# Groups of four batches instead of two, matrices with four rows together, loads in order of need, stores from another queue

### What is the reference?

```python
masked_w = weight * mask[None, :, :]                     # weight (8, 256, 256), mask (256, 256)
w_bot = jnp.einsum('bg,got->bot', cond_8, masked_w)      # cond_8 (32, 8): one 256 x 256 matrix per batch
out = x + jnp.einsum('bnt,bot->bno', x, w_bot) + bias    # x (32, 256, 256), bias (256,), all fp32
```

### What does the change do?

- Work goes in 8 groups of four batches; operations on x, on the matrices and the evictions are twice as wide. The x ring has 3 places of four batches in place of 8 of two, the rings of high and low parts 3 in place of 4.
- `w_raw` holds, for each run of four rows of a matrix, the four rows of batch 0, then of batch 1, and so on, 128 runs in all. The matrices of a group are read as 128 stretches of 16 elements, and their parts are written in runs of four.
- Of the four halves of two groups ScalarE evicts three and VectorE one; the last half is shared.
- The first group, now four batches, is multiplied in plain fp32 from matrices that GpSimd copies into the place of used weights. GpSimd casts x of group 1; VectorE makes its low part.
- Loads come in another order, the first weights on SyncE's queue behind a smaller mask load; the matrix that spreads the masks is built on the core, not loaded. `cond_8` and bias come in a small load on ScalarE's queue. The masks use the third x place, results the place of the weights.
- Stores, each of half a group, are issued from GpSimd's queue.

The removed lines of the loads, the stores and the engines' loops are left out below; they stand in the kernel above.

```diff
-PAIRS = B // 2
-PAIR = 2 * N * KC
-HALF = PAIR // 2
+RUNS = KC * CHUNKS * TILES * QU
+NB = 4
+GROUPS = B // NB
+WIDE = NB * N * KC
+SLOT = WIDE // 2
 BY_SPREAD = 2
...
+XS = 3
+RS = 3
 SLOTS = 4
...
+WARM = 5
...
+        w_raw = sb("w_raw", [P, RUNS, B, RT])
+        w_hi = sb("w_hi", [P, RS, NB, KC * O], F32R)
+        w_lo = sb("w_lo", [P, RS, NB, KC * O], F32R)
...
+        masks = x_ring[:, XS - 1, :].rearrange("p (c f) -> p c f", c=CHUNKS - BY_SPREAD)
...
         def raw_slot(u, s):
             at = 2 * ((u % KC) * CHUNKS + u // KC) + s
-            return w_raw[:].rearrange("p m b -> p (m b)")[:, at * PAIR:(at + 1) * PAIR]
-        def raw_pair(i):
-            return w_raw[:, :, 2 * i:2 * i + 2].rearrange("p m b -> p b m")
+            return w_raw[:].rearrange("p m b r -> p (m b r)")[:, at * SLOT:(at + 1) * SLOT]
+        def raw_part(g, lo, hi):
+            return w_raw[:, :, NB * g + lo:NB * g + hi, :]
+        def part(w, g, lo, hi):
+            return w[:, g % RS, lo:hi].rearrange("p b (m r) -> p m b r", r=RT)
+        def w_first(h, k):
+            return weights[:, h + 1, :].rearrange("p (b k o) -> p b k o", b=NB, k=KC)[:, :, k, :]
+        def result(g, h):
+            return weights[:, (2 * g + h) % SLOTS, :]
+        def product(g, h):
+            return slots[:, (2 * g + h) % SLOTS, :]
...
-            sp.dma_start(first[:], front).then_inc(front_loaded, 16)
-            for c in range(1, CHUNKS):
+            def load_group(g):
+                sp.dma_start(x_ring[:, g % XS, :], x[g]).then_inc(x_loaded[g % XS], 16)
+            sp.dma_start(few_masks[:], few).then_inc(few_loaded, 16)
+            for h in range(2):
+                cols = slice(h * BANK, (h + 1) * BANK)
+                sp.dma_start(weights[:, 0, cols], weight[0, :, cols]).then_inc(first_loaded[h], 16)
+            sp.dma_start(weights[:, 1, :], weight[1]).then_inc(chunk_loaded[0], 16)
+            for c in range(BY_SPREAD, CHUNKS):
+                sp.dma_start(masks[:, c - BY_SPREAD, :], mask[c - BY_SPREAD]).then_inc(chunk_loaded[c - 1], 16)
                 sp.dma_start(weights[:, c, :], weight[c]).then_inc(chunk_loaded[c - 1], 16)
...
+            for g in range(XS - 1):
+                load_group(g)
+            sp.wait_ge(masked_by_pool, CHUNKS - BY_SPREAD)
+            load_group(XS - 1)
+            sp.wait_ge(products_ready, HO)
+            load_group(XS)
+            for g in range(1, GROUPS - XS):
+                sp.wait_ge(x_lo_ready, g)
+                load_group(g + XS)
...
             for c in range(BY_SPREAD, CHUNKS):
                 pool.wait_ge(chunk_loaded[c - 1], 32)
-                nc.gpsimd.tensor_tensor(weights[:, c, :], weights[:, c, :], out_ring[:, c, :],
+                nc.gpsimd.tensor_tensor(weights[:, c, :], weights[:, c, :], masks[:, c - BY_SPREAD, :],
                                         ALU.mult).then_inc(masked_by_pool, 1)
+            for h in range(HO):
+                for k in range(KC):
+                    unit = (h + 1) * CHUNKS - KC + k
+                    pool.wait_ge(raw_by_act, unit + 1)
+                    pool.wait_ge(raw_by_dve, unit + 1)
+                    at = k * RUNS // 2 + h * RUNS // 4
+                    nc.gpsimd.tensor_copy(
+                        w_first(h, k).rearrange("p b (m r) -> p m b r", r=RT),
+                        w_raw[:, at:at + RUNS // 4, 0:NB, :]).then_inc(w_first_ready, 1)
             pool.wait_ge(x_loaded[1], 16)
             nc.gpsimd.tensor_copy(x_hi[:, 1, :], x_ring[:, 1, :]).then_inc(x_hi_first, 1)
-            pool.wait_ge(x_hi_first, 1)
-            nc.gpsimd.tensor_tensor(x_lo[:, 1, :], x_ring[:, 1, :], x_hi[:, 1, :].bitcast(F32),
-                                    ALU.subtract).then_inc(x_lo_first, 1)
+            def store(g, h):
+                pool.dma_start(out[g, h], result(g, h)).then_inc(stored[(2 * g + h) % SLOTS], 16)
+            for g in range(GROUPS - 1):
+                pool.wait_ge(out0_by_act, g + 1)
+                store(g, 0)
+                if g % 2:
+                    pool.wait_ge(out1_by_act, g // 2 + 1)
+                else:
+                    pool.wait_ge(out1_by_dve, g // 2 + 1)
+                store(g, 1)
+            pool.wait_ge(out0_by_act, GROUPS)
+            store(GROUPS - 1, 0)
+            for s, done in enumerate((out1_by_act, out1_by_dve)):
+                pool.wait_ge(done, GROUPS // 2 + s)
+                cols = slice(s * BANK, (s + 1) * BANK)
+                pool.dma_start(out[GROUPS - 1, 1, :, cols], result(GROUPS - 1, 1)[:, cols]
+                               ).then_inc(stored[SLOTS - 1], 16)
+            for s in range(SLOTS):
+                pool.wait_ge(stored[s], 16 * (HO * GROUPS // SLOTS + (s == SLOTS - 1)))
...
+            def multiply_group(g):
+                pe.wait_ge(x_lo_ready, g)
+                pe.wait_ge(w_lo_ready, g + 1)
                 for h in range(HO):
-                    for b in range(2):
-                        dst = slots[:, i % SLOTS, h * HALF + b * N:h * HALF + (b + 1) * N]
+                    if g >= 2 and h == 0:
+                        pe.wait_ge(out0_by_act, g - 1)
+                    elif g >= 2 and g % 2:
+                        pe.wait_ge(out1_by_act, g // 2)
+                    elif g >= 2:
+                        pe.wait_ge(out1_by_dve, g // 2)
+                    for b in range(NB):
+                        dst = product(g, h)[:, b * N:(b + 1) * N]
                         for k in range(KC):
-                            wh, wl = (w[:, i % WS, b, k * O + h * P:k * O + (h + 1) * P] for w in (w_hi, w_lo))
-                            xh, xl = (v[:, i % TS, (k * 2 + b) * N:(k * 2 + b + 1) * N] for v in (x_hi, x_lo))
+                            wh, wl = (w[:, g % RS, b, k * O + h * P:k * O + (h + 1) * P] for w in (w_hi, w_lo))
+                            xh, xl = (v[:, g % RS, (k * NB + b) * N:(k * NB + b + 1) * N] for v in (x_hi, x_lo))
                             nc.tensor.matmul(dst, wh, xh, start=(k == 0), stop=False)
                             nc.tensor.matmul(dst, wh, xl, start=False, stop=False)
                             last = nc.tensor.matmul(dst, wl, xh, start=False, stop=(k == KC - 1))
+                        if g == GROUPS - 1 and h == 1 and b == 1:
+                            last.then_inc(last_half_ready, 1)
                     last.then_inc(products_ready, 1)
...
+            pe.wait_ge(raw_by_act, UNITS - 1)
+            pe.wait_ge(raw_by_dve, UNITS - 1)
+            pe.wait_ge(x_loaded[0], 16)
+            for h in range(HO):
+                pe.wait_ge(w_first_ready, KC * (h + 1))
+                for b in range(NB):
+                    for k in range(KC):
+                        last = nc.tensor.matmul(product(0, h)[:, b * N:(b + 1) * N],
+                                                w_first(h, k)[:, b, :],
+                                                x_ring[:, 0, (k * NB + b) * N:(k * NB + b + 1) * N],
+                                                start=(k == 0), stop=(k == KC - 1))
+                last.then_inc(products_ready, 1)
...
+            act.dma_start(smalls[:], small).then_inc(smalls_loaded, 16)
...
+            def high_x(g):
+                act.wait_ge(x_loaded[g % XS], 16 * (g // XS + 1))
+                if g > RS:
+                    act.wait_ge(products_ready, HO * (g - RS + 1))
+                nc.scalar.copy(x_hi[:, g % RS, :], x_ring[:, g % XS, :]).then_inc(x_hi_ready, 1)
+            def high_weights(g, lo=0, hi=NB):
+                if g > RS:
+                    act.wait_ge(products_ready, HO * (g - RS + 1))
+                nc.scalar.copy(part(w_hi, g, lo, hi), raw_part(g, lo, hi)).then_inc(w_hi_ready, 1)
+            def finish(g, h, done, cols=slice(0, SLOT)):
+                j = 2 * g + h
+                act.wait_ge(products_ready, j + 1)
+                if j >= SLOTS:
+                    act.wait_ge(stored[j % SLOTS], 16 * (j // SLOTS))
+                nc.scalar.activation(result(g, h)[:, cols], product(g, h)[:, cols], ACT.Identity,
+                                     bias=bias(h)).then_inc(done, 1)
             for u in range(UNITS):
                 act.wait_ge(unit_ready, 2 * u + 1)
                 nc.scalar.copy(raw_slot(u, 0), slots[:, 2 * (u % 2), :]).then_inc(raw_by_act, 1)
-            high_weights(1)
+            act.wait_ge(raw_by_act, UNITS)
+            act.wait_ge(raw_by_dve, UNITS)
+            high_weights(1, 0, 2)
+            high_weights(1, 2, 4)
+            high_weights(2)
+            act.wait_ge(smalls_loaded, 16)
+            finish(0, 0, out0_by_act)
             high_x(2)
...
+            high_x(3)
+            high_weights(3)
+            for g in range(1, GROUPS):
+                finish(g, 0, out0_by_act)
+                if g % 2 and g < GROUPS - 1:
+                    finish(g, 1, out1_by_act)
+                if g + RS < GROUPS:
+                    high_x(g + RS)
+                    high_weights(g + RS)
```

(142 more changed lines are left out.)

68 lines of the change are left out of this document (10 added, 58 removed).

### What did one profiled run look like?

The page is one execution under the profiler, slowest core; times in us unless marked ns, Lnnn a source line. Parts: engine busy times, 40 slices in busy tenths (PEclk is TensorE's granted clock), DMA queues, the critical chain, the costliest instruction groups (busy, mean ns, idle before and its releaser), DMA issues.

```text
span 84.7 us, 1645 instructions
## 1 busy us (share of the span) xinstructions
PE 64.9 (77%) x680; PEld 59.7 (71%) x680; DVE 69.3 (82%) x58; ACT 62.9 (74%) x54; POOL 9.8 (12%) x13
## 2 busy tenths in 40 slices
PE   5994898575898996967959696976969696876940
PEld 5953687464888895876949695875969596776930
DVE  2016989478189999999999999999999999999530
ACT  2300487376899999999999999999999999803210
POOL 5200299870000000000000000000000000000000
PEclk9999999999999999999999999999999999999997
DMA  2899999999205268969695977965235160614395
GB/s 23 238 404 419 424 410 405 410 408 406 91 0 145 103 230 273 275 232 339 263 327 219 294 279 252 281 254 219 103 145 205 46 248 8 246 48 201 145 394 204
DMA packets 5911, 20.35 MB, mean 240 GB/s; under 512 B 656, under 2 KB 656, under 8 KB 5904
## 3 DMA queue, kind: packets, MB, share of 16 engines
q1 hardware_dynamic: 5616, 19.73, 63.4%
q10 hardware_dynamic: 288, 0.52, 1.6%
HBM read 11.86 MB, written 8.39 MB: 239 GB/s over the span
## 4 chain that ended last, share of the span: by engine, by line
DVE 67%; PE 10%; issue 8%; DMA 8%; ACT 2%; ACTq 0%; DVEq 0%
DVE w_lo L371 30%; DVE x_lo L365 19%; DVE out_ring L380 10%; DMA weights<-in_weight 8%; DVE w_raw L386 6%; PE slots L244 6%; ACT w_hi L318 2%; PE slots L268 1%; DVE weights L360 1%; PE slots L270 1%; PE slots L269 1%; PE slots L235 1%; DVE weights L356 1%; ACTq L300 0%; DVEq L379 0%
## 5 line engine op out<-in xcount | busy, mean ns | idle before, releaser
L268 PE MATMUL slots<-x_hi,w_hi 128*128 128x256 f32 x120 | 34.7, 289 | 10.2 <-DVE w_lo L371 9.5
L371 DVE TENSOR_TENSOR w_lo<-w_raw,w_hi 128x1024 fp32r<-128x1024 f32 x15 | 32.1, 2139 | 2.1 <-ACT w_hi L318 2.1
L270 PE MATMUL slots<-x_hi,w_lo 128*128 128x256 f32 x120 | 33.5, 279 | 0.0
L269 PE MATMUL slots<-x_lo,w_hi 128*128 128x256 f32 x120 | 33.5, 279 | 0.0
L318 ACT CAST w_hi<-w_raw 128x1024 fp32r<-128x1024 f32 x15 | 32.7, 2183 | 0.4 <-DVE w_raw L386 0.4
L268 PEld LDWEIGHTS slots<-x_hi,w_hi 128*128 128x128 f32 x120 | 22.5, 188 | 12.8 <-issue 8.2
L269 PEld LDWEIGHTS slots<-x_lo,w_hi 128*128 128x128 f32 x120 | 22.6, 188 | 0.0
L270 PEld LDWEIGHTS slots<-x_hi,w_lo 128*128 128x128 f32 x120 | 22.6, 188 | 0.0
L365 DVE TENSOR_TENSOR x_lo<-x_ring,x_hi 128x1024 fp32r<-128x1024 f32 x14 | 17.7, 1263 | 0.0
L326 ACT ACTIVATE out_ring<-slots,first 128x512 f32<-128x512 f32 x16 | 11.5, 720 | 5.5 <-PE slots L270 5.5
L332 ACT COPY w_raw<-slots 128x1024 f32<-128x1024 f32 x8 | 8.0, 1013 | 10.2 <-PE slots L244 10.2
(11 more groups left out here) (19 smaller groups left out, 12.4 us busy)
## 6 DMA issues: line engine op xcount, KB each, us to landing
x_ring<-in_x SPq DMA_DIRECT2D x16, 512.0 KB, 7.4
out<-out_ring SPq DMA_DIRECT2D x15, 512.0 KB, 2.9
weights<-in_weight SPq DMA_DIRECT2D x3, 512.0 KB, 7.1
out_ring<-in_mask SPq DMA_DIRECT2D x2, 512.0 KB, 8.5
weights<-in_weight ACTq DMA_DIRECT2D x2, 256.0 KB, 5.4
out<-out_ring SPq DMA_DIRECT2D x2, 256.0 KB, 2.4
first<-in_front SPq DMA_DIRECT2D x1, 321.0 KB, 4.1
```

Of the source, the lines that this page charges most:

```text
L268: nc.tensor.matmul(dst, wh, xh, start=(k == 0), stop=False)
L269: nc.tensor.matmul(dst, wh, xl, start=False, stop=False)
L270: last = nc.tensor.matmul(dst, wl, xh, start=False, stop=(k == KC - 1))
L371: nc.vector.tensor_tensor(w_lo[:, i % WS], raw_pair(i), w_hi[:, i % WS].bitcast(F32), ALU.subtract).then_inc(w_lo_ready, 1)
```

### How fast was the old version?

| | |
|---|---|
| time, median of 3 runs (lowest to highest) | 87.53 us (86.04 to 87.6) |
| profiled execution: time, span | 86.45 us, 84.7 us |
| busy: TensorE, VectorE, ScalarE, GpSimd | 64.9, 69.3, 62.9, 9.8 us |
| granted TensorE clock, mean | 0.993 of full |
| DMA moved, mean rate, rate from 4 to 21 us | 20.35 MB, 240 GB/s, 404 to 424 GB/s |
| ScalarE eviction of 128x512 from PSUM, mean | 0.72 us |
| ScalarE copy of 128x1024 from PSUM, mean | 1.01 us |
| share of the chain that ended last: VectorE, TensorE, DMA | 67%, 10%, 8% |

### What happened to the run time?

Change in run time: -11.5%.

The changed kernel takes 76.45 us (median; 75.96 to 77.34) against 86.84 us for the kernel before (86.04 to 87.6): ratio 0.885, 95% interval 0.879 to 0.891. The profiled execution is one of its slower ones, with 75.2 us of span where the others had 73.8 to 74.4.

What follows compares the result with a forecast made beforehand. The prediction took all engines as level at 5.1 to 5.8 us a group; 26.5 + 41 + 1.5 + 3.4 made 72.4 us of span, 74.5 with the step to time. It predicted 74.0 us, range 71.0 to 79.5.

Steps and rivals of the forecast that it cites:

- the price of contiguous x: High and low parts of a group's matrices, read in the new layout: 2.4 us on VectorE, 2.1 on ScalarE.
- seven groups at 41 us: Middle of the kernel: all engines level, TensorE needing 5.6 to 5.8 us for a group's 48 matmuls; about 41 us.
- the late load of x of group 3: Middle of the kernel: the late fourth x load and ScalarE's wait behind it add about 1.5 us.
- Loads in order of need: Front: first weights land near 5.5 us instead of 7.6; last raw part ends near 19.7 instead of 21.5.
- The terms of the start: Front: first matrices laid out by 20.5 us, group 0 7.8 us, half under the last evictions; group 1 starts near 26.5.
- straight to group 1: TensorE at the start: group 0 costs 7.8 us, half under the last evictions, then group 1 starts near 26.5 us.
- the sum: Whole kernel: 26.5 of start + 41 for seven groups + 1.5 for the late load + 3.4 of tail, 72.4 us of span.
- the 3.4 us between the last matmul and the end: End of the kernel: a tail of 3.4 us, taken as before the change.
- the forecast's own sum: Whole kernel: 72.4 us of span, with 1.8 to 2.8 us between span and time, gives 74.5 us.
- between span and time: Added to the summed span of 72.4 us to reach the time: 1.8 to 2.8 us.

### Why was the prediction right, and in which steps it missed?

**The main cause.** The order of the elements of the matrices in SBUF made the whole gain: by itself it gives as much as the whole change. Read one element in every 32, the high and low parts cost ScalarE and VectorE 2.18 and 2.14 us for 1024 elements, VectorE needed 3.7 us for a pair of batches, and TensorE, with 2.8 us of work, waited for it. Read in stretches of 16 elements and written in runs of four, they cost 0.95 and 1.14 us, and TensorE runs 88 matmuls in ten microseconds in place of 66. Shown from both sides: with the layout alone put back the kernel took 84.5 us (0.989 of the kernel before), its parts at 4.0 us for 2048 elements; with the layout alone added to the kernel before it took 75.6 us (0.884), while the whole change gives 0.885. The prediction took the price of contiguous x for them, and they came out at just that: 2.28 us for both on VectorE and 1.91 against 1.90 on ScalarE over 2048 elements (forecast 2.4 and 2.1). The Trainium skill, page "SBUF — State Buffer", section "Specifications (TRN2)", gives SBUF lines of 16 bytes and asks for at least two hits in each line for full bandwidth; four fp32 elements fill one. The traces agree, for 128x2048 on VectorE: 3.97 us at a distance of 128 bytes between elements, 2.28 in stretches of 16 and runs of four. Runs of two were not run.

**TensorE as the bound.** The prediction set seven groups at 41 us, bound by TensorE at 0.117 to 0.12 us a matmul, and added 1.5 for the late load of x of group 3. Measured: 40.7 us from first to last matmul, with 0.9 us of waiting in front of group 3 inside it. The late load was named rightly and over-priced by some 0.6 us, the groups by 1.2.

**The front: missed.** Loads in order of need were to end the last raw part at 19.7 us. It ended at 21.95, no earlier than before (21.45). The first weights were there near 6.2 us, 1.4 earlier than before, but the second, which followed them, at 8.5, and GpSimd's first masked weights began at 11.2 us, where they had begun at 10.1. With the loads of x held back until the third weights were there, these times and the time of the kernel (76.1 us) were the same, so it is not x that delayed them. Two things remain, and neither was tried by itself. From 2 to 6 us the DMA engines moved 257 GB/s, where they had moved 307 (from 4 to 6 us 270 against 402); the first loads now have shorter rows. And the loads did not land in the order in which they were issued: with x held back 3.0 MB had moved when the third weights were there, though only 2.3 MB stand up to them; the forecast took it that what is issued first lands first. Part of the miss is variation: with the same loads in front the last raw part ended between 21.1 and 22.5 us in the six traces that there are. The terms of the start missed by 2.7 us in all: 26.5 forecast, 29.2 measured, 2.25 of them up to the last raw part.

**GpSimd beside VectorE: missed.** The forecast let TensorE go from the plain fp32 product of group 0 straight to group 1. It ended that product at 27.7 us and stood 1.5 us for VectorE's low part of x. No term of the sum held a collision. VectorE's first low part of the matrices of group 1 took 2.49 us beside GpSimd's cast, which ended at 24.52; the next, alone, 1.21. The surplus of 1.28 us is nearly the 1.41 us in which both ran: VectorE stood still. With the cast moved ahead, the two parts took 2.36 us together instead of 3.62. The Trainium skill, page "SBUF — State Buffer", section "SBUF: two separate sides", has VectorE and GpSimd take a shared pair of ports by an exclusive lock when VectorE has two inputs in SBUF and GpSimd reads there; the trace agrees, with 1.28 of 1.41 us. Yet the run with the cast moved was slower, 78.1 us (0.913): TensorE started group 1 1.7 us earlier, met the load of x of group 3, which was there only 0.5 us earlier, and stood 2.1 us in place of 0.9. So the 1.2 us that the collision had cost were given back at that load. Behind it the granted clock was 0.62 of full for 4 us, which cost 1.8 us more in that trace; that it does so in every execution is not shown. Taking the collision away alone is no gain here, as long as that load stays where it is.

**The end: missed by 1.9 us.** The prediction kept the 3.4 us between the last matmul and the end; it was 5.3. Stores issued by GpSimd move their data as fast (the last data went by 73 us, 2 us behind the issue), but the span ended 2.2 us later. With the last three stores alone issued by SyncE the stretch behind the last eviction fell from 4.5 to 2.4 us, and with all stores there it was 2.5 us and the kernel took 73.6 us (0.860). So the separate queue for stores costs about 2 us at the end and bought nothing that these runs show. The kernel with only the last three moved came to 0.877, about 0.7 us of gain and not 2: in its trace the start came 0.5 us later than in the changed kernel, behind a stretch from 9 to 15 us at a granted clock of 0.50. What GpSimd does between its last data and the end is left open. The Trainium skill, page "DMA: Bandwidth & Descriptors", section "Anatomy of one DMA — SWDGE (gpsimd) path", fits such a transfer by 2.0 us plus its bytes at 436 GB/s, which makes 2.6 us for 256 KB as an estimate; the profile agrees, with 2.5 us from issue to landing, the median of the two stores of that size. The other 1.7 us pass behind the landing.

**The sum.** Forecast 26.5 + 42.5 + 3.4 = 72.4 us of span; measured 29.2 + 40.7 + 5.3 = 75.2. The misses of start and end, 2.7 and 1.9 us, were partly made up by the middle, 1.8 below the forecast, so that the time, 76.45 us, fell 2.45 above the point and within the range of 71.0 to 79.5. That part of the agreement is luck: errors of opposite sign. Against the spans of the other three executions, 73.8 to 74.4 us, the sum is 1.4 to 2.0 us short. The point of 74.0 also lies 0.5 below the forecast's own sum, 74.5. The forecast allowed 1.8 to 2.8 us between span and time; 2.8 comes out only if the median time (87.53) is set against the span of another execution (84.7). Within one profiled execution it is 1.75 us before and 2.14 after.

**The other parts of the change.** Groups of four, the other share of evictions, the fp32 first group and the order of loads gave 1% while the strided reads were there, and no more than the layout alone (0.885 against 0.884) with stores on GpSimd's queue once they were gone, for then TensorE is full in either grain: 88 matmuls in ten microseconds in pairs and in groups. With stores on SyncE's queue the wide form stands at 0.860 against 0.884 for the layout alone, 2.1 us apart. That layout-only kernel also carried a copy of the first pair's matrices by GpSimd, and its first fp32r matmul came 1.8 us later than in the kernel before, so the difference is an upper bound on what they give, and most of it may be that copy.

### What carries over to other kernels?

Compare the nanoseconds of one operation with those of the same operation on contiguous data of the same size: where they differ by about two, as 2.18 and 1.08 us here on ScalarE, look at the order of the elements first: it was the cost here. Whoever writes the buffer can choose the order, and here that was free: the copies that write the matrices took 1.22 us on VectorE and 1.01 on ScalarE before and after. Price the end of the kernel by itself when a store changes its queue: it is exposed in full. And before a start is made earlier, look what the work meets behind it: time gained ahead of a load that does not move is given back at that load.

### What was not expected of the hardware?

- Reading fp32 in stretches of 16 elements, and reading and writing the parts in runs of only four, cost nothing against fully contiguous data: 2282 ns against 2285 ns for 128x2048 on VectorE, 1908 against 1904 on ScalarE.
- A VectorE subtraction with both inputs in SBUF stood still for nearly the whole time in which GpSimd's cast ran beside it: 2.49 us in place of 1.21, with 1.41 us together.
- The last store of 256 KB from GpSimd's queue landed 2.5 us from its issue, little later than one from SyncE's queue (2.2 us), but the span ended 1.7 us after the landing, and about 0.3 after it from SyncE's.
- After TensorE had stood for 2.1 us in front of group 3 its granted clock was 0.62 of full over the next 4 us, partly at the lower level, 1.2 GHz; after a pause of 0.9 us there in the changed kernel it stayed at 1.00. In six of the eight traces, those of the experiments, the clock was at the lower level for 3 to 7 us, and each time TensorE had stood for 1.2 to 3.4 us during the fall or shortly before it. Yet a stand did not bring a fall each time: the changed kernel's TensorE stood for 2.1 us up to 9.8 us, and its clock stayed at 1.00 until the last matmul.
